# A new order of 593 steps for a two-layer transformer kernel (retention, ternary FFN, causal attention, mixture of experts) on one Trainium2 core

## Chip, cores and metric

The kernel runs on 1 core of one Trainium2 chip. The metric is the device time of one execution in microseconds (us). All other times are in us as well unless marked ns.

## Reference

1024 tokens (2 batches of 512) with 256 features go through two post-norm layers. Each half of a layer adds its result to its input and normalises the sum.

```python
x = _layernorm(x + _L0_attn_ref(x, ...))   # retention
x = _layernorm(x + _L0_ffn_ref(x, ...))    # ternary weights
x = _layernorm(x + _L1_attn_ref(x, ...))   # causal softmax attention
x = _layernorm(x + _L1_ffn_ref(x, ...))    # shared expert + 8 experts, top 2

# _L0_attn_ref: 8 heads of 32
q, k, v, g = x @ w_q + b_q, x @ w_k + b_k, x @ w_v + b_v, x @ w_g + b_g
q, k = rotate(q), rotate(k)                # _theta_shift
sim = einsum('bhnd,bhsd->bhns', q, k / sqrt(32)) * gammas ** distance
ret = groupnorm_per_head(einsum('bhns,bhsd->bhnd', sim, v)) * gn_weight + gn_bias
return (silu(g) * ret) @ w_o + b_o
# _L0_ffn_ref: weights rounded to -1, 0, 1
return bitlinear(sigmoid(bitlinear(x, w1)) * bitlinear(x, w2), w3)
# _L1_attn_ref: 16 heads of 16
return softmax(q @ k.T / 4 + causal) @ v @ Wo + bo
# _L1_ffn_ref
shared = (silu(gate(x)) * up(x)) @ Ws_down * sigmoid(x @ W_sgate.T)
sparse = sum over the token's top 2 of 8 experts of weight * expert(x)
return shared + sparse
```

## The kernel before

The tokens lie in 8 tiles of 128 (t = 0 to 7), four to a batch. Most matmuls take a number as an fp16 head plus an fp16 rest, so each product is three matmuls (head x head, head x rest, rest x head; line 625). ScalarE (ACT) writes the heads, VectorE (DVE) the rests.

The work is cut into 593 steps. One step is a small chain over engines: TensorE (PE) makes a product into PSUM, and ACT, DVE or GpSimd (POOL) read it out. What the change and the prediction speak of:

- `split.i`: piece i of the weights or of x is cut into head (ACT, L953) and rest (DVE, L1196); its stage buffer is then free for a later load by SP. `bias.1` cuts the second half of the bias rows (ACT L959, DVE L1209). `wsum`, `gsum` and `quant` find the thresholds of the ternary weights and round them (ACT L999, DVE L1316).
- Retention, tile t: `proj.t` (PE L625, copied out by ACT at L965), `rot.t` (DVE L1220, then POOL L1519 and L1520 beside DVE L1229 and L1230), `tqk.t` (PE transposes L682, ACT L1029), `sc.t.h` (scores of half the heads, PE L690, evacuated by ACT at L984; POOL multiplies by the decay mask, L1526), `kv.t` (state, PE L697; DVE reads it out of PSUM at L1238 or L1241), `ret.t` (PE L710 and L715, ACT L1009 and L1011), `vr.t` (variance per head, PE L723; DVE L1253, POOL L1533, ACT L1017), `rx.t` (PE L730, DVE L1259), `yg.t` and `yh.t` (gate and head and rest of y, DVE L1270 and L1276), `wo.0.t` (PE L625, DVE L1175), `ln.0.t`, `tx.0.t` (PE L751).
- First FFN, per batch b: `up.b.m` (PE L768), `cut`, `dn.t` (PE L779), `ln.1`, `tx.1`.
- Second attention: `qk`, `tq` (PE L800), `mx.b.i.h` (maximum of the scores of tile i: PE L810 and L813, DVE L1353), `tm`, then `se.b.g.j.s` (scores again, PE L829; exp on ACT L1082, causal select on POOL L1579), `pv` (PE L839), `ya`, `ty`, `wo.2`, `ln.2`, `tx.2`.
- Mixture of experts: `rt`, `rc`, `rk`, `sx`, `rb` (router, places of the rows, scatter to DRAM; one step of `rb` is DVE L1422), `su`, `sh`, `sd` (shared expert; DVE adds it at L1441), and for 30 blocks of 128 rows `bi`, `bx` (PE L895), `bu` (L917), `bt` (L924), `bd` (L931; rows go out by an indirect DMA of POOL, L1551). `os.t`, `fin.t` (DVE L1183) and `ln.3` (POOL L1562, DVE L1293) end the token tile t.

What sets the order is a table written out by hand, the string `ORDER` at lines 97 to 130. Each word is a kind of step, and stands for the next step of that kind that is still waiting; behind a colon stands the PSUM tile of a step with a matmul: `a0` to `a2` are three tiles of two banks, `b0` and `b1` two of one bank. `schedule` (L238) turns the words into the list `SCHEDULE` and asserts the dependences between steps. Each engine's program walks through this one list and issues what its own part of each step is:

```python
for step in SCHEDULE:
    kind, n = step[0], NTH[step]
```

So the table is the in-order queue of PE, ACT, DVE and POOL at once: a step that is put further ahead is ahead of the others on every engine that it uses. Before a PE step writes into its tile, `claim` (in PE's program) waits until the reader of the tile's last user is done:

```python
last = PLACE[step][2]
...
    wait(reader[last[0]], NTH[last])
```

Loads by SP stand in an order of their own; those of stage buffers wait for the DVE part of the split that used the buffer before (`rest_cut`).

Of the kernel before, what the change touches and what calls it, by code (L numbers as in the profile page):

```python
# [78 lines left out]
def pieces():  # L79
# [19 lines left out]
    split sc:a1 sc:a2 wsum rot kv:b0 proj:a0 ret:b0 tqk:b1 rot vr:a0 proj:a1 tqk:b1 sc:a0 sc:a2 rx:b0 kv:b1 kv:b0
    wsum sc:a2 rot yg tqk:a1 yh ret:b0 sc:a0 sc:a1 rot vr:b1 wo0:b1 gsum:a1 proj:a2 quant ln0 rx:b1 sc:a1 tqk:a0  # L100
    ret:b0 sc:a0 vr:b0 yg quant proj:a1 tx0:a0 yh ret:b1 vr:a2 quant rx:b0 yg rot proj:a0 rx:b1 yg kv:a1 tqk:a0
    rot kv:b1 yh sc:a0 sc:a1 sc:a0 wo0:a2 split tqk:a0 ret:a2 wo0:b0 bias yh vr:b1 ln0 wo0:b0 rot kv:a0
    ret:b1 rx:b0 sc:a1 tqk:b1 sc:a0 sc:a2 yg ln0 ln0 yh tx0:a1 tx0:b0 split sc:a0 tx0:a2 vr:b1 wo0:b0 ln0
    ret:b1 rx:b0 vr:b1 up:a1 split cut up:a0 up:a2 cut cut rx:b0 up:a1 cut yg up:a2 yh cut up:a0 cut wo0:b0 tx0:b0
    yg dn:b1 ln1 yh ret:a0 vr:b1 dn:b0 dn:b1 ln1 rx:b1 yg ln1 tx1:b0 yh tx1:a1 dn:a2 tx1:a1 ln0 ln1 wo0:a0
    wo0:b0 qk:a2 tx1:b0 ln0 ln0 qk:a1 split qk:a0 tq:a2 tq:a1 tx0:b1 qk:a0 mx:a2 tq:a0 mx:a2 mx:a1 mx:a0
    tq:a1 mx:a2 tm:b1 mx:a1 mx:a0 mx:a1 mx:a2 tm:b0 mx:a1 mx:a2 mx:a0 mx:a1 mx:a0 mx:a2 tx0:b0 mx:a1 tm:b1
    tx0:a2 mx:a0 mx:a1 up:a2 up:a0 mx:a1 cut up:a2 cut mx:a0 up:a1 mx:a0 mx:a1 cut cut up:a2 tm:a1 cut se:a1
    se:a2 up:a0 se:a1 pv:b0 cut se:a0 se:a2 dn:b1 ln1 pv se:a2 pv se:a0 se:a2 pv tx1:b1 pv:b0 split dn:b1
    split split se:a2 se:a1 se:a0 ln1 dn:b1 split ln1 qk:a0 pv se:a1 tx1:a2 tx1:b1 split pv se:a1 pv se:a0  # L110
    split qk:a2 qk:a1 se:a2 se:a0 dn:b1 pv:b0 se:a2 pv se:a0 ln1 tx1:b1 pv split se:a0 se:a2 qk:a1 split pv
# [1558 lines left out]
```

## Time and profile before

| | |
|---|---|
| median of 3 runs | 429.35 |
| lowest, highest | 426.02, 431.05 |
| profiled execution, device time | 428.79 |
| its span in the trace | 427.1 |
| mean granted TensorE clock | 0.928 of full speed |

The trace is of one profiled execution. Its span, 427.1, is the time from the first to the last recorded instruction, and the device time of that execution is 1.69 longer. Places in the trace are given in us from the start of the span. A row in brackets says how long the engine was idle before the instruction, and what released it.

### The profile page before, as it was taken

What the parts mean: (1) busy time and instruction counts of PE and PEld (TensorE: products, weight loads), DVE (VectorE), ACT (ScalarE), POOL (GpSimd) and SP (SyncE); (2) the same over time, 40 slices, a digit from 0 to 9 for tenths busy, and PEclk for the clock granted to TensorE, in tenths of its full rate; (3) what the DMA queues carried; (4) which work ended last, traced back from release to release, by engine and by line L of the source; (5) the groups of instructions that cost most, each with busy time, mean ns of one, the idle gap of its engine ahead of it and who ended that gap; (6) DMA issues with size and microseconds to landing.
All of it is one profiled execution on the core that took longest, in us unless ns stands there. A gap on an engine that the chain in (4) does not pass through costs nothing.

```text
span 427.1 us, 7480 instructions
## 1 busy us (share of the span) xinstructions
PE 354.1 (83%) x2700; PEld 203.5 (48%) x2700; DVE 299.3 (70%) x775; ACT 221.8 (52%) x464; POOL 178.1 (42%) x218
## 2 busy tenths in 40 slices
...
GB/s 237 333 246 220 220 234 271 59 2 48 44 1 51 2 0 2 0 125 149 49 51 2 0 2 1 52 51 124 65 14 43 58 75 151 75 148 100 88 143 67
DMA packets 25976, 38.48 MB, mean 90 GB/s; under 512 B 2258, under 2 KB 21266, under 8 KB 25938
## 3 DMA queue, kind: packets, MB, share of 16 engines
...
q14 instruction: 14, 0.11, 0.1%
HBM read 30.88 MB, written 17.49 MB: 113 GB/s over the span
## 4 chain that ended last, share of the span: by engine, by line
PE 53%; DVE 23%; ACT 14%; issue 4%; POOL 3%; DMA 1%; SPq 1%; POOLq 0%; DVEq 0%; ACTq 0%
PE psum_a L625 8%; DVE arena_mixers L1353 7%; PE psum_a L877 6%; PE psum_a L931 5%; PE psum_a L768 5%; PE psum_a L917 4%; ACT arena_mixers L1082 4%; PE psum_b L625 3%; PE psum_b L839 2%; ACT cut_weights L953 2%; PE psum_a L690 2%; PE psum_a L800 2%; PE psum_a L829 1%; PE psum_b L779 1%; PE psum_b L924 1%
## 5 line engine op out<-in xcount | busy, mean ns | idle before, releaser
L1562 POOL TENSOR_TENSOR ln_rstd<-ln_mean_var,minus_half 128x1 f32<-128x1 f32 x32 | 22.3, 697 | 68.5 <-DVE ln_mean_var L1187 68.4
L625 PE MATMUL psum_a<-cut_weights,x_transposed 128*128 128x512 f16 (+1 forms) x210 | 38.8, 335 | 13.6 <-DVE cut_weights L1196 12.4
L1353 DVE TENSOR_REDUCE arena_mixers<-psum_a 128x2 f16<-128x768 f32 (+3 forms) x44 | 47.2, 1126 | 1.0 <-PE psum_a L813 0.9
L1082 ACT ACTIVATE arena_mixers<-psum_a 128x1024 f32<-128x1024 f32 (+2 forms) x48 | 40.7, 887 | 7.7 <-PE psum_a L829 7.6
L1551 POOL DMA_INDIRECT expert_out<-block_out,arena_ffn x30 | 29.4, 979 | 26.4 <-ACT block_out L1131 23.0
L1579 POOL TENSOR_SCALAR_AFFINE_SELECT arena_mixers<-arena_mixers 128x256 f32<-128x256 f32 (+1 forms) x48 | 24.2, 514 | 35.8 <-ACT arena_mixers L1082 35.7
L877 PE MATMUL psum_a<-x_transposed,cut_weights 128*128 128x512 f16 (+1 forms) x144 | 33.8, 385 | 0.7 <-ACT arena_mixers L1082 0.6
L625 PEld LDWEIGHTS psum_a<-cut_weights,x_transposed 128*128 128x128 f16 x210 | 20.0, 104 | 29.2 <-DVE cut_weights L1196 13.1
L917 PE MATMUL psum_a<-cut_weights,stage 128*128 x180 | 31.6, 314 | 0.8 <-DVE stage L1471 0.4
L1567 POOL TENSOR_TENSOR arena_ffn<-arena_ffn 128x512 f16<-128x512 f32 (+1 forms) x12 | 14.1, 1181 | 42.5 <-ACT arena_ffn L1054 42.5
L839 PE MATMUL psum_b<-arena_mixers 128*32 128x512 f32 (+3 forms) x256 | 24.1, 454 | 7.1 <-POOL arena_mixers L1579 5.2
L1196 DVE SCALAR_TENSOR_TENSOR cut_weights<-stage,cut_weights 128x1024 f16<-128x1024 f32 (+3 forms) x21 | 23.7, 1150 | 8.7 <-ACT cut_weights L953 8.4
L931 PE MATMUL psum_a<-cut_weights,stage 128*128 (+1 forms) x180 | 27.6, 273 | 0.7 <-DVE stage L1471 0.5
L810 PE MATMUL psum_a<-constants 128*128 128x128 f16 x128 | 15.9, 235 | 8.8 <-DVE arena_mixers L1353 7.4
L768 PE MATMUL psum_a<-x_transposed,arena_ffn 128*128 128x512 f16 (+1 forms) x96 | 22.0, 380 | 0.6 <-DVE x_transposed L1299 0.6
L1131 ACT ACTIVATE block_out<-psum_a,arena_ffn 128x256 f32<-128x256 f32 x30 | 14.2, 473 | 14.7 <-PE psum_a L931 14.7
L877 PEld LDWEIGHTS psum_a<-x_transposed,cut_weights 128*128 128x128 f16 (+1 forms) x144 | 13.7, 101 | 16.9 <-issue 1.4
L917 PEld LDWEIGHTS psum_a<-cut_weights,stage 128*128 128x128 f16 x180 | 16.0, 98 | 11.4 <-issue 2.7
L953 ACT ACTIVATE cut_weights<-stage 128x1024 f16<-128x1024 f32 (+4 forms) x21 | 18.2, 900 | 4.5 <-DVE stage L1156 3.6
L1546 POOL TENSOR_TENSOR arena_ffn<-arena_ffn 128x512 f16<-128x512 f32 (+1 forms) x12 | 13.9, 1159 | 13.9 <-ACT arena_ffn L1106 13.6
L931 PEld LDWEIGHTS psum_a<-cut_weights,stage 128*128 128x128 f16 (+1 forms) x180 | 14.0, 96 | 11.5 <-issue 7.6
L829 PE MATMUL psum_a<-arena_mixers 64*128 64x512 f16 (+3 forms) x128 | 15.5, 311 | 4.3 <-ACT arena_mixers L1082 2.2
(252 smaller groups left out, 837.5 us busy)
## 6 DMA issues: line engine op xcount, KB each, us to landing
...
```

The source lines that it names most:

```text
L625: ins = mm(dst, lhs[k][a], rhs(k, b, col), start=(k == 0 and a == 0 and b == 0), stop=(bias_at is None and k == n - 1 and a == 1))
L768: ins = mm(ps[0:rows, gu, :], w, XT[:, a, k, n * TB * P:(n + 1) * TB * P], start=(k == 0 and a == 0), stop=(k == KD - 1 and a == 1))
L839: ins = mm(ps[32 * s:32 * s + 32, j * P:TB * P], V[:, b * TB + j, 4 * g + s, :], PE1[:, j % 2, s, 0:(TB - j) * P], start=(j == 0), stop=(j ...
L877: ins = mm(ps[0:rows, gu, :], w[:, a, k, at:at + rows], XT[:, c, k, b * TB * P:(b + 1) * TB * P], start=(k == 0 and a == 0 and c == 0), st ...
L917: ins = mm(ps[:, 0:2 * FE], XBT[:, j % DEEP, a, k, :], up[k][c], start=(k == 0 and a == 0 and c == 0), stop=(k == KD - 1 and a == 1))
L931: ins = mm(ps[:, 0:D], HBT[0:rows, j % DEEP, a, k, :], down[j][k][c], start=(k == 0 and a == 0 and c == 0), stop=(k == 1 and a == 1))
L953: nc.scalar.activation(dst, src, ACT.Copy, scale=SA if name == "xT" else SW).then_inc(head_cut, 1)
L1082: ins = nc.scalar.activation(heads, by_row_tile(ps, se_heads(j))[:, :, :, 0:w], ACT.Exp, scale=1.0 / 16)
L1196: v.scalar_tensor_tensor(rest, src, SA if PIECES[i][0] == "xT" else SW, head, ALU.mult, ALU.subtract).then_inc(rest_cut, 1)
L1353: v.tensor_reduce(ST[:, i, 0, h0:h0 + n_h, 48].rearrange("p (h s) -> p s h", s=2), by_row_tile(ps, n_h)[:, :, :, 0:(i + 1) * P], AX.X, ALU ...
L1551: g_.indirect_dma_start(expert_out[:, :], bass.IndirectOffsetOnAxis(ap=blk_to[:, j:j + 1], axis=0), OB[:, j % 4, :], None).then_inc(return ...
L1579: g_.affine_select(out=part, in_=part, compare_op=ALU.is_ge, fill=0.0, base=0, pattern=[[0, se_heads(j)], [1, P]], channel_multiplier=-1). ...
```

## The change

The string `ORDER` is replaced by another one. It has the same 593 words, so the same steps and the same instructions; their order is another in all stages, and so are most of the PSUM tiles. `bu` and `bd`, which took only tiles of `a` before, now take those of `b` too, and `tqk`, `ret`, `vr`, `kv` and others change between the kinds of tiles as well. The table is two lines shorter, so every later line has a number that is lower by 2 in the changed kernel. One line of it, the first:

```diff
 ORDER = """
-    cen split bias cen split cen split split proj:a1 rot split pg:a0 pg:a2 proj:a1 tqk:b1 wsum proj:a1 split split
+    cen split cen split cen split bias proj:a2 split split pg:a0 proj:a2 rot rot wsum pg:a0 proj:a1 tqk:a0 tqk:a2
...
```

What the tables say at the places that the prediction speaks of, with the number of each step put to its word:

- First retention product. Before: `sc.0.0@a1 sc.0.1@a2 wsum.1 rot.1 kv.0@b0 proj.3@a0 ret.0@b0 tqk.1@b1`, with splits 5 to 7 ahead of it. Now: `kv.0@b0 rot.2 sc.0.0@a1 sc.0.1@a0 sc.1.0@a2 split.5 split.6 split.7 proj.3@a0 ret.0@b1 tqk.2@a2`.
- Tiles 3 and 4 of the retention. `rot.3` stands ahead of `proj.4` now. Then: `proj.5@a0 rx.1@a0 vr.2@b0 yg.1 quant.1 quant.2 proj.6@a1 ret.3@b1 tqk.4@a1 vr.3@a0`; here `rx.1` and `tqk.4` take the tile of the step of `proj` just ahead of them.
- End of the first batch. Before: `wo.0.2@b0 bias.1 yh.3 vr.4@b1 ln.0.1 wo.0.3@b0`. Now: `yh.3 tx.0.0@b0 ret.4@a0 wo.0.2@b1 ln.0.1 tqk.6@a1 tqk.7@b0 vr.4@a0 wo.0.3@b1`, and `bias.1` stands behind `up.0.0`.
- First FFN. Before: `wo.0.5@b0 tx.0.4@b0` and `ret.7@a0 vr.7@b1`, each pair back to back. Now `tx.0.4` goes to b1, and between `ret.7@a2` and `vr.7@a1` stand `rx.6 yg.6 yh.5 dn.0 yh.6`.
- Maxima of batch 0. `split.9` and `split.10` stood around `up.0.0`, and `split.11` just ahead of the run of `mx.0`. Now `split.9` stands just ahead of that run, and `split.10` and `split.11` in it, among the maxima of tile 3.
- End of `se.0`. Before: `se.0.3.2.0@a1 pv.0.3.1 split.20 pv.0.3.2 split.21 split.22 se.0.3.3.0 tq.1.0@a2 tq.1.1@a0`. Now: `se.0.3.1.2@a1 pv.0.3.0 split.19 split.20 split.21 se.0.3.2.0@a2 pv.0.3.1 se.0.3.3.0@a0 tq.1.0@a1 tq.1.1@a2 mx.1.0.0@a1`; `split.22` comes in the middle of `se.1`, behind `rk.3`.
- Router of the second batch. Before: `rb.1@b1 su.1.2@a1 sh.1.1 bt.9 sh.1.2 bu.11@a2 bx.14@b1`. Now: `rb.1@b1 su.1.2@a1 bi.10 bu.11@b0 bt.10@a0 bx.13@a2 bu.12@b1`.
- The tail. Before: `sd.4@a0 sd.5@a2 sd.6@b1 sd.7@a0 os.4 os.5 fin.4`. Now: `os.4 os.5 sd.4@b1 sd.5@b0 sd.6@b1 fin.4 os.6 sd.7@b0 fin.5`.

Three places in the engines' own queues. First ACT, around the first evacuation of retention scores (L984 before, L982 after; `stage` and `cut_weights` are a split, `psum_a` a PSUM tile of the kind `a`, `arena_mixers` the storage of the attention buffers). Before:

```order
L965 ACTIVATE arena_mixers<-psum_a 128x512
L966 ACTIVATE arena_mixers<-psum_a 128x256
L953 ACTIVATE cut_weights<-stage 128x512
L953 ACTIVATE cut_weights<-stage 128x768 x2
L984 ACTIVATE arena_mixers<-psum_a 128x512 x2
L999 ACTIVATE arena_ffn<-arena_ffn 128x2x704
```

After:

```order
L963 ACTIVATE arena_mixers<-psum_a 128x512
L964 ACTIVATE arena_mixers<-psum_a 128x256
L1027 ACTIVATE arena_mixers<-psum_a 128x512 x2
L982 ACTIVATE arena_mixers<-psum_a 128x512 x3
L951 ACTIVATE cut_weights<-stage 128x512
L951 ACTIVATE cut_weights<-stage 128x768 x2
L963 ACTIVATE arena_mixers<-psum_a 128x512
```

The three splits (5 to 7) stood ahead of the first two evacuations of scores; they now stand behind the first three, and behind the two of `tqk`.

Then DVE at the same place, around the read of the first state (L1238 before, L1236 after) out of `psum_b0`. Before:

```order
L1220 TENSOR_TENSOR arena_mixers<-arena_mixers 128x512 x2
L1196 SCALAR_TENSOR_TENSOR cut_weights<-stage,cut_weights 128x512
L1196 SCALAR_TENSOR_TENSOR cut_weights<-stage,cut_weights 128x768 x2
L1229 TENSOR_TENSOR arena_mixers<-arena_mixers 128x16x16
L1230 TENSOR_TENSOR arena_mixers<-arena_mixers 128x16x16
L1238 TENSOR_TENSOR arena_mixers<-psum_b0,arena_mixers 128x256
L1220 TENSOR_TENSOR arena_mixers<-arena_mixers 128x512
```

After:

```order
L1244 SCALAR_TENSOR_TENSOR arena_mixers<-arena_mixers 128x1024
L1218 TENSOR_TENSOR arena_mixers<-arena_mixers 128x512
L1236 TENSOR_TENSOR arena_mixers<-psum_b0,arena_mixers 128x256
L1227 TENSOR_TENSOR arena_mixers<-arena_mixers 128x16x16
L1228 TENSOR_TENSOR arena_mixers<-arena_mixers 128x16x16
L1194 SCALAR_TENSOR_TENSOR cut_weights<-stage,cut_weights 128x512
L1194 SCALAR_TENSOR_TENSOR cut_weights<-stage,cut_weights 128x768 x2
L1218 TENSOR_TENSOR arena_mixers<-arena_mixers 128x512
```

The read of the state stood behind three rests of splits and one rotation; it now stands ahead of both.

Last DVE in the tail, from the shared expert's addition for the second batch (L1441 before, L1439 after) to `fin.4` (`z<-arena_mixers,residual`). Before:

```order
L1293 TENSOR_SCALAR residual<-z,ln_mean_var,ln_rstd 128x256
L1441 SCALAR_TENSOR_TENSOR residual<-psum_a0,shared_gate,residual 128x256
L1441 SCALAR_TENSOR_TENSOR residual<-psum_a2,shared_gate,residual 128x256
L1441 SCALAR_TENSOR_TENSOR residual<-psum_b1,shared_gate,residual 128x256
L1441 SCALAR_TENSOR_TENSOR residual<-psum_a0,shared_gate,residual 128x256
L1183 TENSOR_TENSOR z<-arena_mixers,residual 128x256
L1186 BN_STATS ln_stats<-z 128x6
L1187 BN_AGGR ln_mean_var<-ln_stats 128x2
```

After:

```order
L1291 TENSOR_SCALAR residual<-z,ln_mean_var,ln_rstd 128x256
L1439 SCALAR_TENSOR_TENSOR residual<-psum_b1,shared_gate,residual 128x256
L1439 SCALAR_TENSOR_TENSOR residual<-psum_b0,shared_gate,residual 128x256
L1439 SCALAR_TENSOR_TENSOR residual<-psum_b1,shared_gate,residual 128x256
L1181 TENSOR_TENSOR z<-arena_mixers,residual 128x256
L1184 BN_STATS ln_stats<-z 128x6
L1185 BN_AGGR ln_mean_var<-ln_stats 128x2
L1439 SCALAR_TENSOR_TENSOR residual<-psum_b0,shared_gate,residual 128x256
```

The sum and the statistics of tile 4 now stand ahead of the last of the four additions.

## Rows read from the trace of the kernel before

**Rows 1.** The page: span, and each engine's busy time, share and instructions
```profile
span 427.1 us, 7480 instructions
PE 354.1 (83%) x2700; PEld 203.5 (48%) x2700; DVE 299.3 (70%) x775; ACT 221.8 (52%) x464; POOL 178.1 (42%) x218
```

**Rows 2.** Windows: us, PE busy, PEld, DVE, ACT, POOL, PEclk, DMA share, GB/s
```profile
68.00:100.00 32.00, 27.31 (x190) 20.30 (x189) 19.87 (x50) 15.03 (x33) 15.69 (x16) 0.63 0.33 96
218.00:252.00 34.00, 28.09 (x261) 17.07 (x260) 32.54 (x48) 9.16 (x12) 2.27 (x3) 0.80 0.00 1
300.00:417.00 117.00, 112.33 (x782) 68.83 (x780) 88.35 (x323) 52.66 (x152) 55.18 (x60) 1.00 0.28 88
```

**Rows 3.** Timeline of PE: start, us, operation, idle before and its releaser
```profile
36.12 0.65 PE L715 MATMUL psum_b<-arena_mixers 128*32 128x128 f32 x16 [2.75 <-issue]
...
48.79 0.66 PE L682 MATMUL psum_a<-constants,arena_mixers 128*128 128x128 f32 x4 [1.54 <-DVE arena_mixers L1230]
...
65.59 0.61 PE L723 MATMUL psum_a<-constants,arena_mixers 128*128 128x4 f32 x4 [2.16 <-ACT arena_mixers L1011]
...
69.86 0.44 PE L730 MATMUL psum_b<-constants,arena_mixers 128*128 128x128 f32 x2 [1.11 <-ACT arena_mixers L1017]
...
82.90 1.46 PE L625 MATMUL psum_b<-cut_weights,y_transposed 128*128 128x256 f16 x6 [1.95 <-DVE y_transposed L1276]
...
100.36 2.96 PE L768 MATMUL psum_a<-x_transposed,arena_ffn 128*128 128x512 f16 x13
...
113.20 0.41 PE L751 MATMUL psum_b<-constants,residual 128*128 128x128 f32 x2 [1.00 <-DVE z L1175]
...
117.29 0.61 PE L723 MATMUL psum_b<-constants,arena_mixers 128*128 128x4 f32 x4 [1.02 <-ACT arena_mixers L1011]
...
213.82 0.85 PE L839 MATMUL psum_b<-arena_mixers 128*32 128x384 f32 x8 [2.82 <-POOL arena_mixers L1579]
...
294.37 0.41 PE L895 MATMUL psum_b<-constants,arena_ffn 128*128 128x128 f32 x2 [1.18 <-DMA arena_ffn<-expert_in]
```

**Rows 4.** Timeline of ACT, then of DVE, ahead of the first retention product
```profile
29.42 2.12 ACT L953 ACTIVATE cut_weights<-stage 128x512 f16<-128x512 f32 x3
31.41 1.10 ACT L984 ACTIVATE arena_mixers<-psum_a 128x512 f32<-128x512 f32 x2
...
30.20 3.93 DVE L1196 SCALAR_TENSOR_TENSOR cut_weights<-stage,cut_weights 128x512 f16<-128x512 f32 x3
...
35.60 0.41 DVE L1238 TENSOR_TENSOR arena_mixers<-psum_b,arena_mixers 128x256 f32<-128x256 f32 x1
```

**Rows 5.** Timeline of PE: the first matmuls of proj.3 and of proj.4
```profile
30.93 2.12 PE L625 MATMUL psum_a<-cut_weights,x_transposed 128*128 128x512 f16 x12
...
38.65 4.00 PE L625 MATMUL psum_a<-cut_weights,x_transposed 128*128 128x512 f16 x12
```

**Rows 6.** Windows, columns as in rows 2: three short stretches
```profile
38.00:44.00 6.00, 6.00 (x22) 3.44 (x22) 1.18 (x3) 1.30 (x4) 2.48 (x2) 0.50 1.09 230
84.00:98.00 14.00, 14.00 (x90) 11.02 (x92) 7.85 (x21) 6.67 (x15) 6.10 (x7) 0.50 0.11 29
142.00:154.00 12.00, 8.47 (x95) 4.58 (x92) 11.96 (x13) 3.07 (x3) 0.00 (x0) 0.99 0.00 1
```

**Rows 7.** Timeline of DVE: the rest of bias.1
```profile
81.26 1.25 DVE L1209 SCALAR_TENSOR_TENSOR bias_rows<-arena_mixers,bias_rows 2x1024 f16<-2x1024 f32 x1
```

**Rows 8.** Lines apart: engine, operation xcount: ns min/median/max, first and last start, forms
```profile
L1196 DVE SCALAR_TENSOR_TENSOR cut_weights<-stage,cut_weights x21: 680/1220/1481, 10.5 to 217.5; 128x1024 f16<-128x1024 f32 x11, 128x874 f16<-128x874 f32 x5, 128x512 f16<-128x512 f32 x3, 128x768 f16<-128x768 f32 x2
...
L1422 DVE TENSOR_TENSOR arena_ffn<-arena_ffn x2: 283/1757/3231, 286.1 to 351.3; 128x120 f32<-128x120 f32 x2
...
L1229 DVE TENSOR_TENSOR arena_mixers<-arena_mixers x8: 409/422/952, 20.2 to 85.6; 128x256 f32<-128x256 f32 x8
```

**Rows 9.** Timeline of DVE in the tail: fin.4 and fin.5
```profile
416.80 0.42 DVE L1183 TENSOR_TENSOR z<-arena_mixers,residual 128x256 f32<-128x256 f32 x1
...
417.82 0.42 DVE L1183 TENSOR_TENSOR z<-arena_mixers,residual 128x256 f32<-128x256 f32 x1
```

More of the change, by code:

```diff
@@ L97 @@
 ORDER = """
-    cen split bias cen split cen split split proj:a1 rot split pg:a0 pg:a2 proj:a1 tqk:b1 wsum proj:a1 split split
[L99 to L111, printed above, removed]
-    pv:b1 se:a2 se:a0 se:a1 pv split pv split split se:a1 tq:a2 tq:a0 pv mx:a1 ya:b0 ya:b1 mx:a1 ty:b0 ty:b1
```

46 lines of the change are left out of this document (29 added, 17 removed).

## Prediction

> **What bounds the kernel now.** I read the page first [rows 1]. PE is busy 354.1 of the span's 427.1, DVE 299.3. No instruction is added or removed, so the change can only win PE's 73 idle microseconds, lose more of them, or change the speed at which PE's work runs. The windows come next [rows 2]: they say where those 73 lie. From 300 to 417 PE idles 117 − 112.33 = 4.67; a new order finds next to nothing there. From 68 to 100 it idles 4.69, at a mean granted clock of 0.63. From 218 to 252 DVE, not PE, is the bound (32.54 of 34.00). Last the timeline of PE, of which I took every idle time of 1 us or more at a place that the two tables order differently [rows 3]. The number in the brackets is the wait, the name behind it what ended it. These waits are in-order queues at work: what PE waits for stands behind something else on ACT, DVE or POOL. Rivals aside, the change is worth what these waits shrink, less what new waits cost.
>
> **The sum, place by place**, against the profiled execution (428.79: span 427.1 and 1.69 around it; it lies 0.56 under the median of the runs).
>
> *First retention product.* PE waits 2.75 ahead of `ret.0` [rows 3]. `ret.0` takes tile b0, which `kv.0` holds until DVE has read the state; that read ends at 36.01, because on DVE three rests of splits (3.93 from 30.20) and a rotation stand ahead of it [rows 4]. In the new queue the read stands ahead of these, and `ret.0` has b1. What is late next are the scores: their evacuations begin at 31.41, behind three heads of splits (2.12 from 29.42), and POOL's masks follow [rows 4]. These evacuations, too, now stand ahead of the splits. Between 0 and 2.75 I take −2.0, since the masks still have to end. The stretch right behind this wait runs at a clock of 0.50, the lower level [rows 6], and there the 12 matmuls of `proj.4` take 4.00, where those of `proj.3`, before the wait, took 2.12 [rows 5]. If PE doesn't fall idle, that difference goes: −1.9 (bounds −1.9 and 0).
>
> *`tqk.3`* waits 1.54 for POOL's and DVE's rotation of tile 3 [rows 3], which on DVE stands behind `proj.4`'s first term and two states. Now `rot.3` stands ahead of `proj.4`, and `proj.4` with two score steps lies between as cover: −1.5. Cost if that cover is thin: 1.54 stays.
>
> *`vr.3` and `rx.3`* wait 2.16 and 1.11 [rows 3]. Each now has other PE work ahead of it, so −3.3. But the new order has two pairs of its own of this sort: `rx.1` right behind `proj.5` in its tile, so PE stands until ACT has emptied it, and `tqk.4` likewise behind `proj.6`. No row shows this pair; the nearest are the waits for a reading by ACT just behind the matmul, 1.02 and 2.16 (`vr.7`, `vr.3`) [rows 3]. With 0 and 2.16 each as bounds I take 1.5 each, between the two rows: +3.0. Net −0.3.
>
> *End of batch 0.* `wo.0.3` waits 1.95 for the rest of y [rows 3]. `bias.1` is ahead of it on DVE, 1.25 from 81.26 [rows 7], with its head on ACT before. It now stands behind `up.0.0`, where PE has the six products of the FFN to run, and six other PE steps lie between `yh.3` and `wo.0.3`: −1.95. The remaining idle time from 68 to 100 is 4.69 − 1.95 − 1.11 = 1.63 [rows 2, 3]; with the order denser everywhere I take half, −0.8 (bounds −1.63 and 0).
>
> *First FFN.* `tx.0.4` waits 1.00, right behind `wo.0.5`; `vr.7` waits 1.02, right behind `ret.7` [rows 3]. Both pairs are pulled apart: −2.0.
>
> *Maxima of batch 0.* From 142 to 154 DVE is busy 11.96 of 12 [rows 6]. `split.9` and `split.10` had lain around `up.0.0`; two more rests of 1.22 [rows 8] now fall at or into this run, up to 2.44. Some of it meets holes at the run's edges: +1.5 (bounds 0 and 2.44).
>
> *End of `se.0`.* `pv` waits 2.82 for a causal select on POOL (L1579) [rows 3]; the exp ahead of it stands behind heads of splits 20 to 22 on ACT. Now three splits (19 to 21) stand in one lump ahead of the exp of `se.0.3.2.0`, so that tile a2 is late for `tq.1.1` instead: the wait mostly changes its name. −0.7 (bounds −2.8 and +0.5). `split.22` leaves the front of `mx.1`, where DVE is the bound [rows 2], and its rest of 1.22 goes with it: −1.2.
>
> *Mixture of experts.* `bx.0` waits 1.18 for its rows [rows 3]; the chain behind it holds an instruction of `rb.0` that took 3.231 where its twin took 0.283 [rows 8]. On POOL two steps of `sh` now come later, but `split.22` joins this stretch: −0.6. From 300 on there are only 4.67 to win, and `bu.12` now takes the tile of `rb.1`, as `bx.14` did before, one block earlier: 0 (bounds −2 and +3).
>
> *Tail.* `fin.4` and `fin.5` begin 1.02 apart [rows 9], and each later tile keeps such a distance. `fin.4` now goes ahead of `sd.7`, which fills the gap ahead of the second one instead: one such distance, −1.0 (bounds −1.0 and 0).
>
> Sum: −2.0 − 1.9 − 1.5 − 0.3 − 1.95 − 0.8 − 2.0 + 1.5 − 0.7 − 1.2 − 0.6 + 0 − 1.0 = −12.45. So 428.79 − 12.45 = 416.3; rounded, the forecast is **416.5**.
>
> **The rivals.** One per cent of the time, 4.3, is about what a measurement of this kernel tells from no change: below 425.1 is faster, above 433.6 slower.
>
> *The waits only move.* Every wait above is a chain of an instruction on another engine and a pair of semaphores, and PE has the same work to cover it with. For this speaks that the tables trade pairs (`vr.3` for `rx.1`, splits 20 to 22 for 19 to 21). Against it, that most of the removed waits have other steps put between. Priced: `rx.1` and `tqk.4` at their upper bound of 2.16 (+1.3 over what I took), the clock term gone (+1.9) because PE falls idle elsewhere in that stretch, the half of the remaining idle time kept (+0.8), the tail unchanged (+1.0), `tqk.3` half kept (+0.8), the gains at `mx.1` lost to `split.22`'s lump elsewhere (+1.2): 416.3 + 7.0 = about 423.5, from 421 to 427.
> A rule of the Trainium skill bears on the clock: "TensorE: Matmul & The Clock Gate", section "Part 4: PE-mode transpose", says that transposes don't count as work for the clock. The trace agrees so far as this stretch can: from 84 to 98, where the table has transposes (`tqk.7`, `tx.0.1`), the clock is 0.50 though PE was busy 14.00 of 14.00 [rows 6]. By that rule, filling a wait with `tqk` and `rx` would not bring the clock back, and the sum would lose its 1.9.
>
> *The clock stays high from 84 to 98.* There PE is busy all the 14.00 at a clock of 0.50, the lower level [rows 6], right behind the waits of 1.11 and 1.95 [rows 3]. If removing those waits keeps the clock at its upper level, the 14 become 7, and the sum 409 (404 to 410). For it speaks that the clock fell behind waits here and at 38. Against it, that PE was kept full for those 14.00 and the clock still didn't rise; so idle time alone isn't what holds it.
>
> *Slower: DVE and POOL in each other's way.* The same instruction differs in length by when it runs: L1422 took 0.283 and 3.231, L1229 0.409 to 0.952 with a median of 0.422 [rows 8]. A denser order puts more of DVE's two-input instructions beside POOL's work. If all 8 of L1229 and the 8 of its partner L1230 run at the longest, that is 16 × (0.952 − 0.422) = 8.5; if the other L1422 stretches as well, 3.231 − 0.283 = 2.95 more: 11.4. With `mx.0` (+0.9), the experts (+3) and the two new pairs (+1.3) at their upper ends that makes 16.6, against −12.45: +4.2, so 433, from 427 to 438. It decides from 12.45 us of stretched work that lies on the path. Against it: in retention DVE is busy 19.87 of 32.00 [rows 2], so most of such stretch would lie beside PE's work.
> The Trainium skill, "SBUF — State Buffer", section "Who interferes with whom", says of DVE and GpSimd that whoever issues first holds a path they share and the other is held off for all of its instruction. The spread of L1422 is what that would look like; no row here shows which instruction held it.
>
> **How the numbers follow.** The forecast, 410 to 421, gets 0.45. That the waits only move: 0.24, of which 0.11 lie below 425.1 and 0.13 above. The full clock: 0.12. Slower by stretched work: 0.19, of which 0.05 end within 1% and 0.14 above 433.6. Faster is then 0.45 + 0.11 + 0.12 = 0.68, no change 0.13 + 0.05 = 0.18, slower 0.14. The range runs from 406, which holds the greater part of the full-clock case, to 433, which holds all but the slow end; 0.12 or so stay outside above and 0.05 below.
>
> **What would show it.** PE's wait at `ret.0` under 0.8 us, and a granted clock near the upper level from 36 to 44; if PE falls idle there anyway, the first two terms are wrong. The waits at `tqk.3` and `wo.0.3` gone, and waits of some 1.5 at `rx.1` and `tqk.4`. `up.0.0`, at 100.36 now [rows 3], beginning at 92 or earlier: of the terms, 8.45 lie ahead of it. `mx.0`'s run longer by 1 to 2, `mx.1`'s shorter by about 1. `bx.0` waiting under 0.7. `fin.4` ahead of the last addition of `sd`. The prediction is wrong as a whole if `up.0.0` begins after 98, or if the stretch of the experts grows by more than 3.

## The result: 392.82 us, and where the 37 us went

The new table takes 392.82 us (median of 4 runs, 391.39 to 393.26) against 429.82 (426.02 to 431.05) for the kernel before: ratio 0.9147, 95% interval 0.9085 to 0.921. The forecast was 416.5, from 406 to 433: right in its sign, far too small, and the time lies outside the range. The kernel before took 421.6 to 431 in the runs of this case, the longer the lower its mean granted clock (0.955 to 0.93), and the profile of it that is read here, 428.79 at 0.928, is one of the slow ones; against its fastest executions the gain is 29. (The table has 599 words and steps, not the 593 named above.)

The page of the new kernel: span, busy time, and the TensorE clock granted in 40 equal slices (tenths of full speed).

```profile
span 389.7 us, 7487 instructions
PE 330.7 (85%) x2700; PEld 194.0 (50%) x2700; DVE 303.3 (78%) x775; ACT 219.1 (56%) x464; POOL 178.4 (46%) x218
PEclk9999999999999999999996899999999999999996
```

The same row of the kernel before:

```profile
PEclk9997998658999989999989669899999999999996
```

Against [rows 1] the same 2700 matmuls keep PE busy for 330.7 instead of 354.1, and PE idles 59.0 instead of 73.0. So 23.4 of the 37.4 us of span are not waits: they are busy time of the same matmuls. The second row says where most of it comes from: before, the clock was below 0.9 of full speed in ten slices ahead of the last; now in two. (The last one has no matmuls.) The mean granted clock rose from 0.928 to 0.978. By the table of stages below, 20.4 of the 23.4 lie in stages whose clock rose, and 3.0 in stages at 1.00 in both kernels.

The windows view puts both parts into stages. Each stage ends where the first matmul of the next begins: `up.0.0`, `mx.0`, `se.0`, `mx.1`, `se.1`, `bu.0`, `sd.4`, end. Columns: us, PE busy, PE weight loads, DVE, ACT, POOL, clock, DMA share, GB/s. First the kernel before:

```profile
0.00:100.36 100.36, 73.18 (x538) 49.07 (x539) 61.17 (x114) 55.87 (x111) 52.84 (x61) 0.85 0.80 198
100.36:138.00 37.64, 34.16 (x248) 21.03 (x248) 26.20 (x65) 19.50 (x45) 16.63 (x17) 1.00 0.10 29
138.00:173.00 35.00, 27.93 (x240) 14.43 (x239) 29.43 (x33) 13.50 (x23) 4.58 (x4) 0.95 0.00 1
173.00:219.60 46.60, 39.77 (x345) 18.71 (x346) 24.53 (x46) 40.81 (x67) 18.96 (x30) 0.96 0.28 86
219.60:253.30 33.70, 27.79 (x248) 16.62 (x244) 31.71 (x48) 8.85 (x12) 1.71 (x3) 0.80 0.00 1
253.30:301.40 48.10, 40.32 (x320) 15.37 (x319) 33.77 (x140) 30.63 (x56) 24.32 (x37) 0.96 0.19 57
301.40:407.60 106.20, 102.18 (x705) 61.94 (x704) 84.61 (x311) 52.19 (x151) 51.36 (x56) 1.00 0.25 81
407.60:427.10 19.50, 8.76 (x73) 6.34 (x72) 7.92 (x22) 0.47 (x1) 7.69 (x11) 0.82 0.34 108
```

Then the new one:

```profile
0.00:79.98 79.98, 59.45 (x535) 40.00 (x536) 58.10 (x107) 51.71 (x107) 52.20 (x60) 1.00 0.93 238
79.98:115.70 35.72, 33.85 (x248) 21.01 (x246) 28.93 (x69) 20.34 (x46) 17.25 (x19) 1.00 0.09 26
115.70:149.20 33.50, 26.81 (x240) 14.07 (x238) 31.03 (x36) 15.32 (x25) 4.55 (x4) 1.00 0.06 17
149.20:190.80 41.60, 36.99 (x328) 17.04 (x328) 23.21 (x45) 39.45 (x66) 18.97 (x30) 1.00 0.35 108
190.80:224.50 33.70, 27.83 (x257) 17.35 (x257) 31.37 (x46) 9.02 (x13) 1.46 (x3) 0.85 0.01 2
224.50:268.80 44.30, 37.50 (x316) 14.48 (x316) 35.99 (x135) 32.20 (x59) 26.18 (x39) 1.00 0.19 56
268.80:371.50 102.70, 99.53 (x711) 63.71 (x712) 86.75 (x318) 50.55 (x149) 50.07 (x55) 1.00 0.27 85
371.50:389.70 18.20, 8.76 (x73) 6.35 (x72) 7.95 (x23) 0.47 (x1) 7.77 (x11) 0.81 0.38 123
```

| stage | change measured | forecast |
|---|---|---|
| to `up.0.0` (retention) | −20.4 (PE idle −6.65, PE busy −13.7) | −8.45 |
| first FFN | −1.9 | −2.0 |
| `mx.0` | −1.5 | +1.5 |
| `se.0` | −5.0 | −0.7 |
| `mx.1` | 0.0 | −1.2 |
| `se.1` and router | −3.8 | −0.6 |
| experts | −3.5 | 0 |
| tail | −1.3 | −1.0 |

A stage does not hold quite the same steps on both sides: `pv.0.3.2` and `pv.0.3.3`, some 1.3 of PE's work, now stand behind `mx.1.0.0`, so that much of the −5.0 of `se.0` is work that moved into `mx.1`.

Of the waits in [rows 3], these answer in the new kernel (timeline of PE, columns as there):

```profile
36.60 2.12 PE L623 MATMUL psum_a<-cut_weights,x_transposed 128*128 128x512 f16 x12
...
51.93 0.41 PE L728 MATMUL psum_a<-constants,arena_mixers 128*128 128x128 f32 x2 [1.05 <-ACT arena_mixers L964]
56.82 0.41 PE L680 MATMUL psum_a<-constants,arena_mixers 128*128 128x128 f32 x2 [0.82 <-ACT arena_mixers L964]
70.16 0.41 PE L680 MATMUL psum_b<-constants,arena_mixers 128*128 128x128 f32 x2 [1.29 <-DVE x_transposed L1297]
186.13 0.85 PE L837 MATMUL psum_b<-arena_mixers 128*32 128x384 f32 x8 [0.62 <-POOL arena_mixers L1577]
189.40 1.07 PE L798 MATMUL psum_a<-constants,arena_mixers 128*128 128x128 f16 x16 [1.21 <-ACT arena_mixers L1080]
324.14 0.50 PE L929 MATMUL psum_a<-cut_weights,stage 128*128 x3 [1.65 <-DVE stage L1459]
```

The first row is `proj.4`, 2.12 instead of 4.00 [rows 5]. The next two are the new waits at `rx.1` and `tqk.4`, foreseen at 1.5 each. The 1.29 at `tqk.7`, two steps ahead of `wo.0.3`, and the 1.65 at `bd.9` were not foreseen; the 1.21 at `tq.1.1` was. `ret.0`, `tqk.3`, `vr.3`, `wo.0.3` and `bx.0` have no wait (0.07 or less), `rx.3` still has 0.86, and the 2.82 of `pv.0.3.1` is 0.62. Behind the start, no wait of the new kernel is longer than 1.65; the kernel before had four of 1.95 to 2.82.

### The profile page after: what moved, and what is told of

The parts are those of the page before. It is cut to its first block, busy times and chain, and to the rows that moved or that the text cites. A ratio compares the mean times of both kernels' runs of the same rounds, so it can differ in the third digit from the quotient of the medians.

```text
span 389.7 us, 7487 instructions
## 1 busy us (share of the span) xinstructions
PE 330.7 (85%) x2700; PEld 194.0 (50%) x2700; DVE 303.3 (78%) x775; ACT 219.1 (56%) x464; POOL 178.4 (46%) x218
## 4 chain that ended last, share of the span: by engine, by line
PE 45%; DVE 26%; ACT 10%; POOL 10%; issue 6%; DMA 1%; POOLq 0%; SPq 0%; DVEq 0%; ACTq 0%
DVE arena_mixers L1351 9%; PE psum_a L623 7%; PE psum_a L875 5%; PE psum_a L915 4%; PE psum_b L623 4%; PE psum_a L929 4%; POOL arena_mixers L1531 3%; PE psum_b L915 2%; PE psum_b L837 2%; PE psum_a L766 2%; PE psum_b L929 2%; PE psum_a L777 2%; POOL ln_rstd L1560 1%; DVE arena_ffn L1324 1%; ACT arena_mixers L982 1%
## 5 line engine op out<-in xcount | busy, mean ns | idle before, releaser
L1560 POOL TENSOR_TENSOR ln_rstd<-ln_mean_var,minus_half 128x1 f32<-128x1 f32 x32 | 20.4, 638 | 61.9 <-DVE ln_mean_var L1185 61.9
L623 PE MATMUL psum_a<-cut_weights,x_transposed 128*128 128x512 f16 (+1 forms) x210 | 36.9, 323 | 12.5 <-DVE cut_weights L1194 11.3
L875 PE MATMUL psum_a<-x_transposed,cut_weights 128*128 128x512 f16 (+1 forms) x144 | 32.9, 380 | 0.3 <-DVE arena_ffn L1433 0.2
L837 PE MATMUL psum_b<-arena_mixers 128*32 128x512 f32 (+3 forms) x256 | 23.3, 444 | 2.9 <-POOL arena_mixers L1577 2.9
L929 PE MATMUL psum_a<-cut_weights,stage 128*128 (+1 forms) x126 | 19.3, 273 | 1.7 <-DVE stage L1459 1.7
L915 PE MATMUL psum_a<-cut_weights,stage 128*128 x108 | 19.1, 313 | 1.3 <-issue 1.3
L1544 POOL TENSOR_TENSOR arena_ffn<-arena_ffn 128x512 f16<-128x512 f32 (+1 forms) x12 | 13.7, 1154 | 11.9 <-ACT arena_ffn L1104 11.8
L1538 POOL DMA_INDIRECT expert_in<-residual,place_index x16 | 15.8, 988 | 6.0 <-issue 3.6
L1097 ACT ACTIVATE arena_ffn<-psum_a 128x512 f32<-128x512 f32 (+1 forms) x12 | 7.2, 596 | 19.7 <-PE psum_a L875 14.6
L827 PE MATMUL psum_a<-arena_mixers 64*128 64x512 f16 (+3 forms) x128 | 14.7, 301 | 4.1 <-ACT arena_mixers L1072 1.2
L1291 DVE TENSOR_SCALAR residual<-z,ln_mean_var,ln_rstd 128x256 f32<-128x256 f32 x32 | 14.6, 472 | 3.7 <-POOL ln_rstd L1560 3.6
```

The lines of the kernel that those rows point to most:

```text
L623: ins = mm(dst, lhs[k][a], rhs(k, b, col), start=(k == 0 and a == 0 and b == 0), stop=(bias_at is None and k == n - 1 and a == 1))
L837: ins = mm(ps[32 * s:32 * s + 32, j * P:TB * P], V[:, b * TB + j, 4 * g + s, :], PE1[:, j % 2, s, 0:(TB - j) * P], start=(j == 0), stop=(j ...
L875: ins = mm(ps[0:rows, gu, :], w[:, a, k, at:at + rows], XT[:, c, k, b * TB * P:(b + 1) * TB * P], start=(k == 0 and a == 0 and c == 0), st ...
L915: ins = mm(ps[:, 0:2 * FE], XBT[:, j % DEEP, a, k, :], up[k][c], start=(k == 0 and a == 0 and c == 0), stop=(k == KD - 1 and a == 1))
L929: ins = mm(ps[:, 0:D], HBT[0:rows, j % DEEP, a, k, :], down[j][k][c], start=(k == 0 and a == 0 and c == 0), stop=(k == 1 and a == 1))
L1560: g_.tensor_tensor(rstd[:, r:r + 1], mv[:, r, 1:2], half[:, 0:1], ALU.pow).then_inc(ln_rstd[layer], 1)
```

## Experiments

**1. Which part of the table does it.** The new table up to one step, and the old order of everything that is left, or the reverse.

```diff
 h1: +ORDER = new[:"up.0.0"] + [w for w in old if not done]
 h2: +ORDER = old[:"up.0.0"] + [w for w in new if not done]
 h3: +ORDER = old[:"pv.1.3.3"] + [w for w in new if not done]
```

> The new table up to up.0.0, and behind it the old table's order of all that is left, with the old tiles. Theory A (the stages are independent, and the front's gain is one half waits that are gone, two thirds a clock that no longer falls): up.0.0 begins at 80 as in the new kernel, the rest takes what it took before (427.1 - 100.4 = 326.7), so the span is 407 and the time 408.5 (405 to 412). Theory B (what is won in front is given back later by the old order of the rest): up.0.0 begins at 80, but the span is above 415.

> The reverse: the old table up to up.0.0, and the new one's order of all that is left. Theory A: up.0.0 begins at 100.4, with half clock around 38, 72 and 82 to 99 as before, and the rest takes 389.7 - 80.0 = 309.7: span 410, time 412 (408 to 415). Theory B: under 405 or above 418.

> The old table up to pv.1.3.3 (all of both attentions), and the new one's order and tiles of all that is left: experts and tail, with bu and bd on both kinds of tiles. Theory A (in the experts the new order wins what short stalls cost that the trace counts as busy): from bu.0 to sd.4 it takes 102 to 104 instead of 106.2, the tail 18.2 instead of 19.5, time 4 to 6 under the kernel before. Theory B (nothing is to win where PE is busy 112 of 117): 106 from bu.0 to sd.4, time 0 to 2 under.

Measured: h1 411.12 (kernel before in those runs 425.56; ratio 0.9621, 0.9554 to 0.9688), `up.0.0` at 79.5. h2 409.84 (0.9599, 0.9533 to 0.9664). h3 421.95 against 427.60 (0.9911, 0.9857 to 0.9965), with 108.9 from `bu.0` to `sd.4` and a tail of 18.3. So front and rest are nearly independent: −14.4 and −15.7. The front counts for 14 here and for 20.4 in the two profiled executions, because h2's profile, with the old front, reaches `up.0.0` at 93.7: the same order, 6.7 sooner than in the profile of before, and what differs is the clock (0.95 against 0.85 over that stretch). Its window up to there:

```profile
0.00:93.70 93.70, 65.00 (x537) 42.99 (x538) 61.37 (x114) 55.69 (x111) 53.19 (x61) 0.95 0.83 212
```

Two more profiles with the same old front agree (h3 and m2: 94.2 and 93.8). In all three the clock is at 0.50 for some 10 us ahead of `up.0.0`, in the profile of before for 30.7. So the long stretch at half clock from 82 to 99 belongs to that one execution, and not to the order. Against h2 the new front wins 13.7: 8.2 of PE's idle time (28.7 to 20.5) and 5.6 of its busy time.

The tail's 1.2 is confirmed. For the experts both theories missed: h3 took longer there than either kernel, at a clock of 0.97, and h2, with the same new words and tiles, took 106.4 at 0.98. What the new kernel wins there (−3.5) was not won again in either.

**2. The clock.** f1 and f2 keep the old order and fill waits with matmuls whose results nobody uses (the lines are shortened); w1 takes the new order and puts one long wait back.

```diff
 f1, f2, in PE's loop of the kernel before (proj.3's product also made twice):
+if step in FILL:
+    claim(step)
+    for _ in range(FILL[step]):
+        mm(ps[:, 0:D], ws[:, 0, W_QKVG:W_QKVG + P], ws[:, 0, W_QKVG:W_QKVG + D], start=True, stop=True)
 f1: +FILL = {vr.3: 14, rx.3: 7, wo.0.3: 10}
 f2: +FILL = {vr.3: 14, rx.3: 7, wo.0.3: 10, tqk.3: 13, ret.6: 4, rx.5: 6}
 w1, in the new table:
-    split split split proj:a0 ret:b1 tqk:a2 wsum vr:b0
+    split split split wsum proj:a0 ret:b1 tqk:a2 vr:b0
```

> The kernel before, order and tiles unchanged, with matmuls added whose results nobody uses: proj.3's product is made twice (14 more matmuls), and 14, 7 and 10 matmuls of 128x256 go into the claimed tile ahead of vr.3, rx.3 and wo.0.3, into the waits of 2.75, 2.16, 1.11 and 1.95. Theory A (idle time of PE brings the clock down): the clock stays at 1.00 for most of 37 to 100 and up.0.0 begins 8 to 15 earlier though PE has more to do, time 414 to 421. Theory B (the kind of work brings the clock down, or the waits are only a sign): half clock where it was, up.0.0 at 100 to 102, time 428 to 431.

> As f1, the kernel before in its order, and three more waits of the retention filled with matmuls that nobody uses: 13 ahead of tqk.3, 4 ahead of ret.6, 6 ahead of rx.5. In f1 the only stretch at half clock between 18 and 94 began at 46.6, behind the wait of 1.91 at tqk.3. Theory A (the clock follows PE's idle time): no half clock from 18 to 94, up.0.0 begins 4 to 6 earlier than in f1 (89 to 91 instead of 94.9), the time is 417 to 421, with 68 matmuls more than the kernel before. Theory B (the clock follows the kind of work, or chance): a stretch at half clock of 7 us or more stays between 36 and 94, time 422 to 427.

> The new kernel with one word moved: wsum.1 from behind tqk.2 to ahead of proj.3, so that on ACT its two instructions (3.0 in sum) stand ahead of the reading of ret.0, for which vr.0 waits. Theory A: vr.0 waits 3.0 to 3.8 instead of 0.59, the clock falls to 0.50 in a stretch that begins between 34 and 41 (the new kernel has none before 205), ret.1 begins at 47 to 50 instead of 42.8, of which 2.4 to 3.2 are the wait and 1.5 or more the clock; time 396 to 399. Theory B: the clock stays 1.00, ret.1 at 45 to 46, time 394 to 396.

Windows of f1, columns as above: the stretch that was at 0.50 before [rows 6], then one that was not.

```profile
37.70:44.60 6.90, 5.82 (x54) 4.02 (x53) 3.52 (x8) 4.21 (x8) 5.17 (x6) 1.00 1.09 230
46.60:56.80 10.20, 9.85 (x63) 6.26 (x62) 2.50 (x9) 3.31 (x8) 4.04 (x5) 0.50 1.11 231
```

With the wait of 2.75 filled, `proj.4` runs at full clock. The next wait, 1.91 at `tqk.3`, was left open, and there the clock fell. f2 fills that one too; its window from 18 to 94, and that of the kernel before:

```profile
18.00:94.00 76.00, 66.97 (x602) 45.84 (x601) 52.54 (x102) 48.94 (x102) 51.05 (x50) 1.00 0.81 198
```

```profile
18.00:94.00 76.00, 61.76 (x481) 42.29 (x479) 48.23 (x92) 45.89 (x94) 46.13 (x46) 0.83 0.83 191
```

Same order, same tiles, 68 matmuls more, and `up.0.0` begins at 90.4 instead of 100.36 (f1: 94.9). Against the other profiles of the old front (93.7 to 94.2) f2 wins 3.5 and f1 nothing, and the times say much the same: f1 424.16 against 425.56 (0.9896, 0.9813 to 0.9978), f2 421.65 against 427.60 (0.9922, 0.9869 to 0.9975), both within 2%. What the fill shows is the clock: in the other profiles of the old front it is at 0.50 for nearly 7 us from 36 on and again from 81 to 84, in f2 nowhere from 18 to 94. Both times are above what was expected (414 to 421 and 417 to 421): in f2's profile the clock falls at 108 and at 285, where that of before has it full. w1 is the counter test, PE and clock of the new order with one word moved:

```profile
36.48 0.38 PE L721 MATMUL psum_b<-constants,arena_mixers 128*128 128x4 f32 x1 [3.03 <-ACT arena_mixers L1009]
```

```profile
36.30:43.10 6.80, 6.62 (x27) 4.48 (x28) 2.19 (x6) 1.51 (x4) 3.77 (x4) 0.50 1.11 240
```

A wait of 3.03 appears, and 6.8 us at half clock come with it. From `ret.0` to `ret.1` it is 14.3 instead of 9.7: 2.4 from the wait, some 2.1 from the clock. The time is 395.14 (394.6 to 398.86), 2.3 over the new kernel, which was not run again beside it. Theory A holds on the clock; `ret.1` at 46.5 and the time lie just under its ranges (47 to 50, 396 to 399).

k1 asks whether the half clock that the new kernel still has, in `mx.1`, costs anything.

```diff
 k1, in mx of the new kernel (b is the batch):
+for _ in range(b):
+    for h in range(mx_heads(i)):
+        mm(out_of[:, h % 2, h // 2, i * P:(i + 1) * P], ident16, below16, start=True, stop=True)
```

> The new kernel with the causal mask of each mx step of batch 1 written twice (64 matmuls more, the second overwrites the first). From 191 to 224 DVE is the bound, and the new kernel's only half clock ahead of the tail lies there (205 to 212 and 219 to 222). Theory A (PE's holes there bring the clock down, and that lengthens the chain): less than 4 us of half clock from 190 to 225, 31.5 to 32.8 from mx.1.0.0 to se.1.0.0.0 instead of 33.7, though PE has more to do; time 390.5 to 392.5. Theory B: 33.5 or more, half clock as before, time 392.5 to 396.

```profile
192.10:226.30 34.20, 28.86 (x321) 19.54 (x321) 31.88 (x46) 8.90 (x13) 1.39 (x3) 0.95 0.01 2
```

The clock rose from 0.85 to 0.95 over the stretch, as in theory A, and the stretch did not get shorter (34.2 against 33.7), as in theory B: DVE is busy 31.88 of it. Time 394.27 (391.36 to 394.87). But k1 gives PE 64 matmuls more, so it does not show that the half clock is free. In w1 this stage has the words and tiles of the new kernel, and the clock happened to stay full:

```profile
194.60:226.50 31.90, 24.19 (x257) 15.12 (x257) 31.08 (x46) 8.94 (x13) 1.40 (x3) 1.00 0.00 1
```

m1 took 31.9 there at 1.00 too. So the new kernel's half clock costs it some 1.8 of the 33.7.

**3. Single waits.** Each of these moves a word or two of one table, or changes two tiles.

```diff
 u1 (before):
-    split split split sc:a1 sc:a2 wsum rot kv:b0 proj:a0 ret:b0 tqk:b1
+    sc:a1 sc:a2 wsum rot kv:b0 split split split proj:a0 ret:b0 tqk:b1
 u2 (before):
+    sc:a1 sc:a2 rot kv:b0 split split split proj:a0 ret:b0 tqk:b1 wsum
 s1 (new):
-    qk:a1 pv se:a0 se:a1 pv:b1 split split split se:a2
+    qk:a1 split split split pv se:a0 se:a1 pv:b1 se:a2
 k2 (new): bi.10 behind su.1.3 (was ahead of bu.11), tqk.7 behind wo.0.3 (was ahead of vr.4)
 k3 (new): rx.1 a0 -> b1, tqk.4 a1 -> a2
```

> The kernel before with one place changed alone: splits 5 to 7 moved from ahead of sc.0.0 to behind kv.0, as in the new table; tiles as before. Theory A (a wait of 2.75 brings the clock down, and work at half clock costs again): the wait at ret.0 goes to under 1, the clock stays 1.00 from 37 to 44, and proj.5 begins 4 to 6 earlier (2 from the wait, 2 to 3.4 from the clock); the later stretches at half clock may move but stay, so the time is 422 to 426. Theory B (only waits count, the clock falls by the kind of work): ret.0 2 earlier, the clock still 0.50 somewhere from 36 to 45, time 426 to 428.

> u1 with its leak mended: in u1 the wait of 2.75 at ret.0 went, and 3.22 came up at vr.0, because on ACT wsum.1 stood ahead of the reading of ret.0. Here splits 5 to 7 go behind kv.0 and wsum.1 behind tqk.1, all else as before. Theory A: no wait over 1.5 between 31 and 40, the clock at 1.00 from 37 to 44, ret.1 begins at 43 to 45.5 (before 49.3, and 48.3 in another execution of that order), time 419 to 423 if the later stretches at half clock stay as they are. Theory B (only the wait counts): ret.1 at 46 to 47, the clock 0.50 somewhere from 36 to 45.

> The new kernel with splits 19, 20 and 21 moved from behind pv.0.3.0 to right behind qk.1.3, so that on ACT their heads (3 of about 1.0) stand ahead of the exps of se.0.3.1, as heads of splits and the copies of qk.1.3 stood ahead of them in the kernel before, where pv waited 2.82. Theory A (se.0 became 5.0 shorter because the exps now go ahead of the splits): a wait of 2 or more at se.0.3.1.2, pv.0.3.0 or pv.0.3.1, a stretch at half clock behind it, 43.5 to 46 from se.0.0.0.0 to mx.1.0.0 (new 41.6, before 46.6), time 395 to 398. Theory B (the wait only changes its name, the place of the splits is of no account): 41 to 43, no half clock there, time 392 to 394.

> The new kernel with two words moved: bi.10 from ahead of bu.11 to behind su.1.3, and tqk.7 from ahead of vr.4 to behind wo.0.3. In the new kernel two DVE instructions of bi.10 take 1.02 and 1.08 beside two multiplications of POOL, and others of the same lines 0.17; bd.9 waits 1.65 behind them; tqk.7 waits 1.29 for the reader of its tile. Theory A (DVE is held while POOL runs, and the waits go with their causes): bd.9 and tqk.7 wait under 0.4, time 389 to 391.5. Theory B (the waits move to the next step): time 392 to 394.

> The new kernel with two tiles changed and the order as it is: rx.1 takes b1 and tqk.4 takes a2, instead of the tile of the step of proj just ahead of each. In the new kernel they wait 1.05 and 0.82 for ACT's reading of proj. Theory A (the two waits cost their length, as the forecast priced them): both under 0.3, up.0.0 begins 1.5 to 2 earlier (78 to 78.5), time 390 to 391.5. Theory B (the next step waits instead, for the chain of the retention is what is late): up.0.0 at 79.5 to 80.5, time 392 to 394.

u1: 425.92 against 425.56 (0.9978, 0.993 to 1.0026). The wait at `ret.0` went, and this row came up two steps later, at `vr.0`:

```profile
37.08 0.38 PE L721 MATMUL psum_a<-constants,arena_mixers 128*128 128x4 f32 x1 [3.22 <-ACT arena_mixers L1009]
```

ACT reads `ret.0` late, since three splits and `wsum.1` stand ahead of that reading:

```profile
30.75 1.38 ACT L997 ACTIVATE arena_ffn<-arena_ffn 128x1408 f16<-128x1408 f32 x1
32.02 1.38 ACT L998 ACTIVATE arena_ffn<-arena_ffn 128x1408 f32<-128x1408 f32 x1
...
33.38 2.09 ACT L951 ACTIVATE cut_weights<-stage 128x512 f16<-128x512 f32 x3
...
36.37 0.65 ACT L1009 ACTIVATE arena_mixers<-psum_b,arena_mixers 128x128 f32<-128x128 f32 x2
```

The clock fell as before. u2 mends that: no wait over 1 us from 31 to 43, the clock 1.00 from 33 to 48. But three smaller waits came up (0.61, 0.93, 0.80), the wait at `tqk.3` grew to 1.91, `ret.1` began at 47.2 (expected 43 to 45.5), and the time was 425.78 against 427.60 (0.997, 0.9905 to 1.0035). At 79 and at 89 the clock fell as well, for 10 us in all. So the first place alone is worth nothing that can be measured.

s1: a wait of 3.44 where the new kernel has 0.62, half the clock there, `se.0` 44.5 instead of 41.6 (before 46.6), time 395.20 (393.3 to 397.25). Theory A holds: 2.9 of `se.0`'s gain of 5.0 is that the exps go ahead of the heads of the splits, and with that the wait and the stretch at half clock behind it go.

```profile
188.06 0.87 PE L837 MATMUL psum_b<-arena_mixers 128*32 128x384 f32 x4 [3.44 <-POOL arena_mixers L1577]
```

k2: 393.88 (392.5 to 395.64): no gain. `bd.9`'s wait went, with the same instructions of DVE now at 0.16 (rows in the last section), but the experts took 102.8 against 102.7. `tqk.7`'s wait of 1.29 passed to its neighbours, `wo.0.3` and `tx.0.1`, and grew:

```profile
69.55 0.38 PE L623 MATMUL psum_b<-cut_weights,y_transposed 128*128 128x256 f16 x2 [1.27 <-DVE z L1173]
...
73.50 0.41 PE L749 MATMUL psum_b<-constants,residual 128*128 128x128 f32 x2 [2.14 <-ACT arena_mixers L1027]
```

k3: 393.86 (391.05 to 396.83): no gain that can be measured. `rx.1` waits 0.18, `tqk.4` not at all, and `vr.3` waits 1.77, as it waited 2.16 in the kernel before [rows 3]; `up.0.0` at 79.2 lies between both theories. The two "bad" tiles buy off the wait at `vr.3`, which is 0.07 in the new kernel.

**4. Tiles or order in the experts.** m1 gives the new order the old kinds of tiles from `bu.0` on, m2 gives the old order tiles of both kinds; each takes the tile unused for longest.

```diff
 m1 (new), 54 steps:  bu, bd: a or b -> a;   bx, bt: a or b -> b
 m2 (before), 95 steps:  bu, bd, bx, bt -> any of a0, a1, a2, b0, b1
```

> The new order in every word, but from bu.0 on every bu and bd takes a tile of a again and every bx and bt one of b, each the one unused for longest (54 steps change their tile). Theory A (that bu and bd may use b is what makes the experts 3.5 shorter): from bu.0 to sd.4 it takes 105 or more instead of 102.7, time 395 to 398. Theory B (the order does it, the kind of tile is of no account): 102 to 104, time 392 to 394.

> The kernel before, its order unchanged; from bu.0 on every bu, bd, bx and bt takes whichever of the five tiles has been unused for longest (95 steps change their tile). Theory A (tiles of both kinds for bu and bd are what shortens the experts): from bu.0 to sd.4 it takes 102 to 104.5 instead of 106.2, time 2 to 4 under the kernel before. Theory B (it takes the new order together with its tiles): 105.5 or more, time within 1.5 of the kernel before.

m1: 404.39 (401.56 to 409.15), 115.1 from `bu.0` to `sd.4`. m2: 440.0 against 424.17 (ratio 1.0393, 1.0347 to 1.0439), 120.5 there. Windows of that stretch, m1 then m2 (before and new: 106.20 and 102.70, above):

```profile
266.30:381.40 115.10, 102.78 (x711) 63.36 (x711) 85.38 (x318) 51.88 (x149) 50.08 (x54) 1.00 0.24 76
```

```profile
296.20:416.70 120.50, 104.51 (x704) 63.35 (x703) 86.53 (x312) 52.91 (x152) 52.16 (x56) 0.97 0.23 73
```

PE idles 12.3 and 16.0 there, against 4.0 and 3.2. So each of these two tile maps, made by a rule and not for their order, costs 12 to 14. They do not show what the order, or the freedom of tiles, would be worth with a map made for it.

## Why the forecast was 24 us too high

**The first retention product and `tqk.3`: right in the profile.** Neither waits now, the clock is full from 33 to 44, `proj.4` is back at 2.12. u1 and u2 add what the forecast did not have: that wait does not go by its own edit, since ACT's queue holds `wsum.1` as well, which the new table also moves.

**`vr.3`, `rx.3` against `rx.1`, `tqk.4`: right in kind.** The new pair costs 1.87 instead of 3.0. `vr.3`'s wait went, but of `rx.3`'s 1.11 there is 0.86 left. So both sides are smaller than forecast, and the small sum (−0.5, forecast −0.3) is in part luck. k3 shows that the new pair is the price for `vr.3`'s wait.

**The first FFN and the tail: right; `wo.0.3`: in part.** −1.9 for −2.0, −1.3 for −1.0. `wo.0.3` has no wait, but `tqk.7`, two steps ahead, has a new one of 1.29, for its tile. PE's idle time up to `up.0.0` fell by 6.65, of which 1.2 lie ahead of the second half of the first product (at 13.34 instead of 14.53), for which the forecast has no term; its terms for waits there sum to 2.0 + 1.5 + 0.3 + 1.95 + 0.8 = 6.55.

**The clock: the step that failed.** The forecast took −1.9, for one stretch of 7 us, and made the long stretch from 84 to 98 a rival with 0.12. Up to `up.0.0` PE's busy time fell by 13.7 against the profile of before, and by 5.6 against h2's; more of the clock came back in `mx.0`, `se.0` and `se.1`, for which the sum has no such term. The windows of [rows 2] had said more: 0.63 from 68 to 100 and 0.80 from 218 to 252. The argument against, that from 84 to 98 PE was full and the clock did not rise, so that "idle time alone isn't what holds it", fell with f2: with the waits ahead filled, the same steps run at 1.00. Most of them do so, from 84 on, in h2 as well, with nothing filled. A stretch at half clock can begin behind a wait and go on through full work; in w1 a wait of 2.4 more cost another 2.1 that way. Why it lasted 17 us in the profile of before is open. The rival was right in its mechanism, then, and its 7 was priced from a stretch that belongs to one execution; forecast and rival together would still have given only 409. How much it is in all can be estimated from the kernel before alone: of its 25 executions in one comparison, the three at a mean clock of 0.955 took 421.6 to 422.0, the five at 0.931 took 430.5 to 430.9, some 9 us for 0.024. Carried on to the new kernel's 0.978, beyond what was measured, this gives 413; so as an estimate some 15 of the 37 us between the two profiles are the clock (19 by the same slope from the profile's own 0.928), and the rest is what the order wins at an equal clock.

The forecast brought in "TensorE: Matmul & The Clock Gate" of the Trainium skill ("Part 4: PE-mode transpose"), that transposes don't count as work for the clock. In f2 and in the new kernel the clock stays at 1.00 through all the transposes of the retention, among other matmuls; no run here had transposes alone. The stretch on which the forecast saw the trace agree, from 84 to 98, is no evidence: transposes are only some 3.6 of its 14 us, and h2 runs `tqk.7` and `tx.0.1` at 1.00 too.

**`mx.0`: wrong in sign.** DVE did get the 1.6 us more work foreseen (29.43 to 31.03 busy), but the stage became 1.5 shorter. I had taken DVE for full from a window of 12 us, 11.96 of 12 [rows 6]; over the whole stage it had 5.6 idle, and the rests fell into that. About half of the 1.5 is the clock: f1, in the old order at 1.00, took 34.2 there instead of 35.0. In `mx.1`, where a rest was taken away, the stage kept its 33.7, with two steps of `pv` more in it.

**`se.0`: −0.7 forecast, −5.0 measured.** The wait did change its name, as forecast (2.82 became 0.62 and 1.21), for −1.0. What the forecast missed is the rest: PE's idle time fell by 2.2 in all, the stretch of 3.4 at half clock behind the long wait went (half of it, 1.7, as an estimate), and some 1.3 of work moved into `mx.1`. I saw three splits in a lump on both sides and did not count what ACT had to do ahead of the exps of `se.0.3.1`; s1 shows that this counts.

**`se.1`, −3.8, and the experts, −3.5:** forecast −0.6 and 0. For `se.1`, `bx.0`'s wait is gone, and about half is the clock: h1, in the old order at 1.00, took 46.2 instead of 48.1. For the experts the bound was the wrong one: PE idle 4.67 of 117 was read as all that could be won, but PE's busy time itself fell from 102.18 to 99.53 at full clock, with about the same matmuls. k2 and k3 repeat the gain, h2 and h3 do not (106.4 and 108.9, with 3.4 and 6.8 us at half clock); m1 and m2 show only that other tile maps lose. What in the busy time became shorter stays open.

**The slower rival was there, and did not decide.** L1227, the twin of L1229 in [rows 8], has a median of 0.842 where it had 0.422, and DVE is busy 4.0 longer with the same instructions; it lies beside PE's work.

**That the waits only move** is what every single edit meant to remove one did (u1, u2, k2, k3), and what the table as a whole did not.
